# Moving weight passes between ScalarE, GpSimd and VectorE in a fused attention and ternary-FFN block

### What does this kernel compute?

```python
h = patches @ W.T + b                                  # 640 tokens x 512
h = h + diff_attention(layernorm(h), wq, wk, wv, wo)   # 10 tokens a clip, causal, 8 heads, two softmaxes a head
def ternarize_weight(w):
    abs_mean = max(mean(abs(w)), 1e-5); thr = 0.7 * abs_mean
    return abs_mean * where(w > thr, 1, where(w < -thr, -1, 0))
y = layernorm(h) @ ternarize_weight(w_fc).T            # w_fc 1280 x 512
h = h + square(relu(y)) @ ternarize_weight(w_proj).T   # w_proj 512 x 1280
```

### What does the change do?

The passes of the folds: ACT's `abs_fc(f)` comes behind the eviction of piece f instead of ahead of it, the threshold of `w_fc` is formed one piece earlier, the four `ternary_fc` run behind `m_lo` 3, 4, 5 and 6 instead of 4, 6, 8 and after the sixth projection unit, and the copy of `bias` goes from DVE to ACT. The passes of the projections: behind each evicted query ACT does one pass over `w_proj` (a sign or a sum) instead of two, chunks 3 and 4 follow the last query, and chunks 5 to 9 come in the first five attention groups. The threshold of `w_proj` is formed in group 6 instead of 3, the split of `wo` runs in groups 4 to 7, POOL makes one `w_proj` chunk ternary instead of two, and DVE nine instead of eight, the last behind FFN chunk 17 instead of 15.

```diff
-PROJ_POOL = {4: 0, 6: 1}
-PROJ_DVE = {1: 2, 3: 3, 5: 4, 7: 5, 9: 6, 11: 7, 13: 8, 15: 9}
+PROJ_POOL = {7: 0}
+PROJ_DVE = {1: 1, 3: 2, 5: 3, 7: 4, 9: 5, 11: 6, 13: 7, 15: 8, 17: 9}
...
-                if g < KD:
-                    wo_lo(g)
-                if g == 4:
+                if 4 <= g < 4 + KD:
+                    wo_lo(g - 4)
+                if g == 7:
                     pool.wait_ge(thr_rdy, 2)
...
-            abs_fc(0)
             for f in range(NPC):
...
-                if f < KD - 1:
-                    abs_fc(f + 1)
+                if f < KD:
+                    abs_fc(f)
+                if f == 9:
+                    act.wait_ge(mt_rdy, NPC)
+                    act.activation(bias[:, :], mt[:, :, P], ACT.Copy).then_inc(bias_rdy, 1)
...
                 if is_q(u):
-                    sign_proj(u // 2 - 2)
-                    abs_proj(u // 2 - 2)
-            for c in (6, 7):
+                    (sign_proj if u % 4 == 0 else abs_proj)(u // 4 - 1)
+            for c in (3, 4):
                 sign_proj(c)
                 abs_proj(c)
-            wo_hi(0)
...
-                if g < KD - 1:
-                    wo_hi(g + 1)
-                if g in (0, 1):
-                    sign_proj(g + 8)
-                    abs_proj(g + 8)
+                if g < 5:
+                    sign_proj(g + 5)
+                    abs_proj(g + 5)
+                if 4 <= g < 4 + KD:
+                    wo_hi(g - 4)
...
-                if f == 2:
+                if f == 1:
                     dve.wait_ge(fabs_rdy, KD)
                     dve.tensor_reduce(psm[:, 0:1], part[:, 0, 0:KD], AX.X, ALU.add).then_inc(ab_rdy, 1)
-                if f == 3:
+                if f == 2:
                     threshold(0, abs_acc[0])
-                if f in (4, 6, 8):
-                    ternary_fc(f // 2 - 2)
+                if 3 <= f < 3 + KD:
+                    ternary_fc(f - 3)
...
-            dve.wait_ge(mt_rdy, NPC)
-            dve.tensor_copy(bias[:, :], mt[:, :, P]).then_inc(bias_rdy, 1)
             dve.wait_ge(bias_rdy, 1)
             evacuate(0, 2)
             m_lo(NPC - 1)
-            evacuate(2, 6)
-            ternary_fc(3)
-            evacuate(6, 14)
+            evacuate(2, 14)
...
-                if g == 3:
+                if g == 5:
                     dve.wait_ge(abs_rdy, HC)
                     dve.tensor_reduce(psm[:, 1:2], part[:, 1, :], AX.X, ALU.add).then_inc(ab_rdy, 1)
+                if g == 6:
+                    threshold(1, abs_acc[1])
                 evacuate(fill[g], fill[g + 1])
-                if g == 3:
-                    threshold(1, abs_acc[1])
...
-                if f == 4:
+                if f == 3:
                     pe.wait_ge(ab_rdy, 1)
                     mm(abs_acc[0], ones[:, :], psm[:, 0:1], True, True).then_inc(ab_mm, 1)
...
-                if g == 4:
+                if g == 6:
                     pe.wait_ge(thr_rdy, 2)
-                if g == 3:
-                    pe.wait_ge(ab_rdy, 2)
-                    mm(abs_acc[1], ones[:, :], psm[:, 1:2], True, True).then_inc(ab_mm, 1)
...
                     apply((g - 5) // 2)
+                if g == 5:
+                    pe.wait_ge(ab_rdy, 2)
+                    mm(abs_acc[1], ones[:, :], psm[:, 1:2], True, True).then_inc(ab_mm, 1)
```

### Where does the old version spend its time?

One profiled execution on the slowest core, in us unless ns is written; L12 is line 12 of the kernel. 1 busy time (PEld: TensorE's weight loads), 2 busy tenths in 40 slices (PEclk: granted clock), 3 DMA queues, 4 the chain that ended last, 5 costly groups with the idle time before them and its releaser, 6 DMA issues.

```text
span 167.8 us, 3387 instructions
## 1 busy us (share of the span) xinstructions
PE 145.9 (87%) x1313; PEld 113.8 (68%) x1319; DVE 116.9 (70%) x262; ACT 81.3 (48%) x191; POOL 43.7 (26%) x66
## 2 busy tenths in 40 slices
PE   1896999993999987999887869999899897899993
PEld 1555999993976876777776648888556585444472
DVE  0189624798847899989998794783999999811121
ACT  3103954333899994554457752245388776100000
POOL 6820200602000067976784546000000000000000
PEclk9999689999599999999999999999999999999999
DMA  5799999851000000000000000000000000011111
GB/s 169 261 363 399 418 407 380 376 187 68 2 0 0 4 0 4 0 4 0 6 0 4 0 2 4 0 0 0 0 0 4 2 0 0 6 63 63 63 63 63
DMA packets 4048, 14.19 MB, mean 85 GB/s; under 512 B 576, under 2 KB 832, under 8 KB 3648
## 3 DMA queue, kind: packets, MB, share of 16 engines
q1 hardware_dynamic: 4032, 13.98, 21.6%
HBM read 12.67 MB, written 1.31 MB: 83 GB/s over the span
## 4 chain that ended last, share of the span: by engine, by line
PE 39%; DVE 31%; ACT 12%; issue 7%; DMA 6%; SPq 3%; DVEq 0%; ACTq 0%
PE bank L906 23%; PE o_ps L906 14%; DMA fc_raw<-w_fc 6%; DVE e L732 4%; DVE mx L729 4%; DVE squ L871 3%; DVE gl L878 3%; DVE ssum L737 3%; ACT qt L492 2%; ACT proj_raw L464 2%; ACT qproj L461 2%; DVE ms L745 1%; DVE v L724 1%; SPq L312 1%; PE bank L1034 1%
## 5 line engine op out<-in xcount | busy, mean ns | idle before, releaser
L906 PE MATMUL bank<-zth,qfc 128*128 128x256 f16 (+2 forms) x84 | 22.0, 293 | 1.2 <-DVE ztl L784 1.1
L906 PE MATMUL bank<-ztl,qfc 128*128 128x256 f16 (+2 forms) x84 | 22.0, 293 | 0.0
L906 PE MATMUL o_ps<-qproj,gh 128*128 128x512 f16 (+1 forms) x60 | 19.6, 344 | 1.7 <-DVE qproj L679 1.7
L906 PE MATMUL bank<-wc,wqkv_s 128*128 128x129 f32 x160 | 20.9, 288 | 0.0
L906 PEld LDWEIGHTS bank<-wc,wqkv_s 128*128 128x128 f32 x160 | 20.2, 204 | 0.6 <-issue 0.5
L906 PE MATMUL o_ps<-qproj,gl 128*128 128x512 f16 (+1 forms) x60 | 19.5, 343 | 0.0
L906 PE MATMUL bank<-ph,mh 128*128 128x360 f32 (+1 forms) x32 | 12.2, 382 | 3.6 <-ACT qt L492 3.3
L899 DVE SCALAR_TENSOR_TENSOR orow<-o_ps,sout,h 128x512 f32<-128x512 f32 (+1 forms) x6 | 4.0, 662 | 15.3 <-PE o_ps L906 15.3
L514 ACT ACTIVATE e<-e,rq 128x512 f32<-128x512 f32 x11 | 7.9, 720 | 13.6 <-DVE e L732 13.4
L376 POOL TENSOR_TENSOR e<-e,ratio 128x256 f32<-128x256 f32 x11 | 6.7, 613 | 25.8 <-DVE ratio L739 25.6
L906 PE MATMUL bank<-kt,qt 64*60 64x60 f32 x352 | 12.0, 218 | 1.3 <-issue 0.8
(11 more groups left out here) (149 smaller groups left out, 342.2 us busy)
## 6 DMA issues: line engine op xcount, KB each, us to landing
wqkv_s<-wqkv SPq DMA_DIRECT2D x10, 512.0 KB, 14.2
fc_raw<-w_fc SPq DMA_DIRECT2D x4, 640.0 KB, 11.5
proj_raw<-w_proj SPq DMA_DIRECT2D x2, 1280.0 KB, 7.2
wo_s<-wo SPq DMA_DIRECT2D x1, 1024.0 KB, 4.9
out<-orow SPq DMA_DIRECT2D x4, 256.0 KB, 2.0
pt<-xT SPq DMA_DIRECT2D x1, 320.0 KB, 3.2
wpos<-w_pos SPq DMA_DIRECT2D x1, 258.0 KB, 2.8
wcol<-w_col SPq DMA_DIRECT2D x1, 256.0 KB, 4.3
```

The costliest lines, as they stand in the source:

```text
L906: return pe.matmul(o, l, r, start=start, stop=stop, skip_group_check=True)
```

### What were the times without the change?

| what | before |
|---|---|
| median of three runs (lowest, highest) | 170.29 us (168.03, 170.43) |
| the profiled execution: time, span | 169.58 us, 167.8 us |
| busy share: PE, DVE, ACT, POOL | 87%, 70%, 48%, 26% |
| last `mt` eviction of the folds begins | 36.40 us |
| first ACT pass over a `w_fc` chunk begins; PE starts again after it | 15.46 us; 17.15 us |
| PE begins the fifth fold; the one-column sum for the first threshold | 23.08 us; 25.09 us |
| one `w_fc` chunk made ternary on DVE: comparison, then combination | 0.88 us, 1.55 us |
| granted TensorE clock, slices from 16.8 us, 21.0 us and 42.0 us (0.9 or more elsewhere) | 0.6, 0.8, 0.5 |
| a 360-column matmul issued at 41.33 us, at 43.22 us | 0.33 us, 0.51 us |
| PE idle just ahead of the output product | 1.7 us, released by DVE `qproj` |

### Faster or slower?

New time over old: 1.0489, so slower.

| | before | after |
|---|---|---|
| median of the runs (lowest, highest) | 169.89 us (168.03, 170.43) | 177.59 us (177.22, 178.20) |
| after / before, 95% interval | | 1.0489 (1.0437 to 1.0542) |
| the profiled execution: time, span | 169.58 us, 167.8 us | 177.22 us, 175.4 us |

The change made the kernel about 8 us slower. The profiled executions show where the 7.6 us of span went, by four landmarks: the first matmul of the scores, the first low part of the transposed attention output (`otl`), the first matmul of the output product, and its end. The first `otl` is read where the chain of waits takes it up, up to 0.08 us behind its start in the timeline, so differences under 0.1 us mean nothing.

What follows compares the result with a forecast made beforehand. Bounds: DVE at the end of the folds, ACT in the first projections, DVE's last ternary chunk, then PE, at the output product. Sum: -3.0 - 0.3 + 2.2 + 1.3 = +0.2 us, so 170.5 us, between 167.6 and 172.8.

Steps and rivals of the forecast that it cites:

- The first projections begin at the same time: End of the folds: the first projections start as before, within half a microsecond, so no gain.
- the two effects in the folds: Folds, on DVE: the bias is freed, but four ternary passes, 2.43 us each, come ahead of the last low parts.
- One ScalarE pass fewer saves 3.0 us, all on the path: First projections: ACT's time per evicted query falls from 1.7 to about 1.15 us, saving 3.0 us over five to six.
- The passes moved into the attention groups fit into ACT's idle time, minus 0.3 us: Attention groups: the moved passes fit ACT's idle time; the threshold's stall in group 3 goes, perhaps 0.3 us saved.
- The ninth chunk costs one more round, 2.2 us: Before the output product, on DVE: the ninth chunk comes two FFN chunks later, about 2.2 us later.
- The clock falls there and costs up to 2 us, counted at 1.3: Before the output product: PE's idle time grows to about 3.9 us; a clock fall costs up to 2, counted 1.3.

### Why was the prediction wrong?

**The cause, outright.** The kernel took 177.6 us instead of 169.9 because of the new split of the passes that make `w_proj` ternary. One chunk on GpSimd, in the late attention groups, held up the attention tail; the ninth chunk on VectorE began the output product 2.2 us later; and behind both waits TensorE ran at half clock for a while. With the split of before and GpSimd's passes out of the attention groups, and everything else of the change kept, the kernel took 1.006 times the time before (1.002 to 1.011) instead of 1.049. The saving that should have paid for it, 2.5 us in the projections, was real but was spent by a start of the projections 2.6 us later.

**"The first projections begin at the same time": the step that failed first.** I forecast that the two effects in the folds cancel, so that the 3.0 us saved on ScalarE stay. A saving of about that size was there: from the third evicted query to the eighth, with one pass over `w_proj` between two queries instead of two, it took 6.23 us instead of 8.72, 2.5 us less. But the third query came at 44.93 us instead of 42.36, 2.6 us later, and TensorE's first projection at 40.41 us instead of 36.55. The two differences are not equal because TensorE, before, had projected three units while ScalarE waited for the late bias.

What came late was VectorE's queue, which I had added up. I had the fifth fold at about 23.7 us, and it began at 23.25. Its first low part came at 27.47 us, and from there VectorE worked for 12.3 us, four ternary passes among it, up to the low part that the first projection waits for. One pass took 2.75 us instead of 1.55, while GpSimd's product ran at the same time. An estimate from these rows, with a fifth fold at full clock: from 23.7 us, 2.8 to the first low part (as measured in a kernel whose only difference is spare matmuls ahead of the output product), 12.3 for the queue and 0.7 to TensorE give 39.5 us, 2.9 us behind 36.55.

I also left out the clock. TensorE had stood idle for 2.06 us until the row of absolute sums was there, the granted clock fell to half, and the fifth fold took 3.27 us and the next 2.20, against about 1.95 at full clock. Behind the wait for the low part the granted clock was 0.61 from 40 to 44 us, so the first units came slowly. I had noted the fall of the clock behind idle times, but applied it only to the output product and not to the place where the change itself makes a new wait. The clock alone is not the cause: with spare matmuls ahead of the output product and the same program in the folds, the fifth fold, which began later there (24.61 us), ran at full clock (2.03 us); its low part came at 27.44 us, and the first projection again began at 40.38 us.

With the one-column sum for the threshold put back by one fold, the fifth fold began at 21.16 us, VectorE's queue 3.5 us earlier, and the scores at 50.08 us instead of 53.77. With one ternary pass put back instead, they began only 0.9 us earlier, since the folds (3.79 and 2.95 us for the fifth and sixth in that execution) were then the limit of the start, and the pass held up the projections in its place.

**"One ScalarE pass fewer saves 3.0 us, all on the path": the size nearly right, in part by luck.** The 2.5 us are not ScalarE's alone. The change also takes VectorE's fourth ternary pass out of the projections. With that pass put back there, the third to eighth query took 7.98 us, only 0.7 less than before, and TensorE waited up to 1.1 us for VectorE's evicted keys. I had counted this pass only as a cost at the start of the projections, and not as a limit inside them.

**"The passes moved into the attention groups fit into ACT's idle time, minus 0.3 us": wrong, plus 2.65 us.** I checked ScalarE and not GpSimd. ScalarE's passes did fit: with GpSimd's two passes taken out of the groups and ScalarE's left in, the attention took 45.59 us, against 45.13 before and 47.78 after. GpSimd's own queue did not. In group 7 it now has two steps of a combination (0.61 and 0.73 us), a part of `wo` (1.28) and the comparison (1.57), 4.2 us, while VectorE's maxima of consecutive groups follow each other by 3.0 to 3.9 us there. It then worked without a gap from 84.11 to 92.29 us, and TensorE's transpose waited 3.07 us for the combination of group 9. Before, the parts of `wo` lay in groups 0 to 3 and the passes in 4 to 7, and the same wait was 0.88 us. All these durations stood in the trace before.

**"The ninth chunk costs one more round, 2.2 us": right.** It took 2.17 us after, and 2.19 us with nine chunks on VectorE as the only edit to the kernel before.

**"The clock falls there and costs up to 2 us, counted at 1.3": right in kind, too small for this run.** The output product took 24.37 us instead of 21.82, 2.55 us more; in four other kernels with the same wait of 3.9 us it lost 1.3 to 1.7 us. With 15 spare matmuls in the idle time it took 21.82 us again, so the wait is shown to be the cause.

**The sum.** Forecast: -3.0 - 0.3 + 2.2 + 1.3 = +0.2 us. Measured in the profiled executions: +0.3 up to the scores, +2.65 in the attention, +2.2 and +2.55 behind it, +7.6 us. The +0.3 is measured against an execution of before whose own folds had lost clock; with the same program up to there and folds at full clock (only the split of `w_proj` changed) the scores began at 51.22 us, and against that the front of the changed kernel loses 2.55 us. About 1 us of the slowdown is left when the split is undone. The attention's 0.5 us above before is part of it; the start (scores at 52.95 us, between 51.22 and 53.50 before) can hold the rest, which no run isolates.

### What carries over to other kernels?

- Work that is moved to an engine "with time to spare" has to be added up on that engine's own queue, group by group, against the pace of the group in which it lands: GpSimd was busy for 23% of the span (26% before) and still set the end of the attention stretch.
- A saving counts only from where its stretch begins: 2.5 us saved in the projections, by ScalarE's and VectorE's passes together, were spent by a start 2.6 us later. VectorE's queue ended last there, and it could not begin before a fold that stood behind a one-column sum, which waits for the last of ScalarE's four passes. Put such a sum behind the work that TensorE can still do: one fold later, it brought the scores forward by 3.7 us.
- A new wait of TensorE of 2 to 4 us can have two prices here: the wait, and half clock after it, which cost 1 to 2.5 us in most executions and nothing in some with waits of 1.9 to 2.4 us.

### What did the runs show of the hardware?

In after the clock fell behind idle times of 2.06 us (ahead of the fifth fold), 3.07 us (attention tail) and 3.87 us (output product); in before it did not fall behind the 1.7 us ahead of the output product. Near 2 us it went either way. The 1.91 us in the folds of before were followed by folds of 2.72 and 2.66 us. The same 2.06 us ahead of the fifth fold left the clock up in the kernel with spare matmuls:

```profile
24.36 0.38 PE L902 MATMUL bank<-psm,ones 128*128 128x1 f32 x2 [2.06 <-DVE psm L697]
24.61 2.03 PE L902 MATMUL bank<-wc,wqkv_s 128*128 128x129 f32 x16
```

So did 2.42 us ahead of the first projection with the split of before and GpSimd's passes behind (granted clock 1.00 from 40 to 44 us). The windows of after around its last two waits (TensorE alone, then all engines; the granted clock is the number ahead of the DMA share):

```profile
88.00:92.30 4.30, 1.06 (x33) 0.98 0.02 6
92.30:95.70 3.40, 3.35 (x16) 0.53 0.00 0
```

```profile
148.30:152.50 4.20, 4.16 (x10) 1.46 (x11) 1.32 (x5) 0.00 (x0) 0.00 (x0) 0.50 0.02 6
```

The fall is to 0.5, the lower of the two levels (1.2 and 2.4 GHz), and its cost behind the same wait of 3.87 us ranged from 1.3 to 2.55 us between kernels. The Trainium skill, "TensorE: Matmul & The Clock Gate", section "What's actually happening", says that the clock has these two states and that idling brings the lower one; the windows, at 0.53 and 0.50, agree.

GpSimd and VectorE held each other up, by turns. In after GpSimd's product of `r_b` and `sel` started first, took 1.73 us, and VectorE's ternary combination took 2.75 us:

```profile
31.11 1.73 POOL L412 TENSOR_TENSOR rsel<-r_b,sel 128x660 f32<-128x660 f32 x1 [8.88 <-ACT r_b L477]
...
31.44 2.75 DVE L686 SCALAR_TENSOR_TENSOR qfc<-fc_raw,thr,below 128x1280 f16<-128x1280 f32 x1
```

Before, VectorE started first, and the same pair took 2.87 us on GpSimd and 1.55 on VectorE:

```profile
29.31 1.55 DVE L686 SCALAR_TENSOR_TENSOR qfc<-fc_raw,thr,below 128x1280 f16<-128x1280 f32 x1
29.44 2.87 POOL L412 TENSOR_TENSOR rsel<-r_b,sel 128x660 f32<-128x660 f32 x1 [8.69 <-ACT r_b L478]
```

The one that comes second pays 1.1 to 1.2 us. So it was in all eight kernels: VectorE's pass took 2.75 or 2.76 us in four, GpSimd's product 2.80 to 2.87 us in the other four. The Trainium skill, "SBUF — State Buffer", section "SBUF: two separate sides", has this as a port pair that the two engines share under an exclusive lock, where whichever starts first keeps it for the whole instruction and the other blocks. These four rows agree with it in kind: in both orders the first ran on for 1.4 us when the second began.
